# Embedding lookups by one-hot matmul: three tiles a lookup instead of two, one more table looked up, and paced gathers

**Profiler page.** One profiled execution on the slowest core, in us unless ns is written; L12 is line 12 of the kernel. 1 busy time (PEld: TensorE's weight loads), 2 busy tenths in 40 slices (PEclk: granted clock), 3 DMA queues, 4 the chain that ended last, 5 costly groups with the idle time before them and its releaser, 6 DMA issues.

```text
span 367.2 us, 13728 instructions
## 1 busy us (share of the span) xinstructions
PE 343.5 (94%) x6224; PEld 312.8 (85%) x6224; DVE 230.6 (63%) x324; ACT 188.9 (51%) x283; POOL 257.3 (70%) x273
## 2 busy tenths in 40 slices
PE   2997878999999999999999999999999999999976
PEld 1897767989898898989989898888989799898875
DVE  5889988856749194774839385693929378342030
ACT  1288664634646264644638265453746347372723
POOL 5778777777777777777777777777777777777100
PEclk9999998999999999999999999999999999999999
DMA  7992262222222222222222222222222222222000
GB/s 212 262 242 74 61 223 87 61 52 58 69 52 57 56 66 58 55 53 61 64 54 59 54 68 58 54 53 60 64 59 54 54 70 55 54 58 54 14 5 2
DMA packets 11755, 26.84 MB, mean 73 GB/s; under 512 B 4652, under 2 KB 5804, under 8 KB 11570
## 3 DMA queue, kind: packets, MB, share of 16 engines
q0 software_dynamic: 8512, 17.45, 18.7%
q1 hardware_dynamic: 3186, 8.52, 8.1%
HBM read 25.95 MB, written 0.01 MB: 71 GB/s over the span
## 4 chain that ended last, share of the span: by engine, by line
PE 75%; POOL 9%; issue 6%; DMA 3%; ACT 3%; DVE 2%; DVEq 0%; POOLq 0%; ACTq 0%
PE sum_bank L592 30%; PE vec_bank L619 13%; PE work L644 10%; POOL rows L311 9%; PE vec_bank L605 7%; PE work L653 6%; PE work L640 4%; DMA rows<-in_tbl,ids_all 3%; PE id_bank L566 2%; PE work L633 1%; DVE late L356 1%; PE work L659 1%; PE work L729 1%; ACT parts L399 1%; DMA ids_all<-in_ids 1%
## 5 line engine op out<-in xcount | busy, mean ns | idle before, releaser
L311 POOL DMA_INDIRECT rows<-in_tbl,ids_all x266 | 256.5, 964 | 82.9 <-issue 78.6
L346 DVE TENSOR_TENSOR onehot<-id_bank,row_f 125x1024 fp32r<-125x1024 f32 x150 | 174.7, 1219 | 91.9 <-PE sum_bank L592 48.3
L592 PE MATMUL sum_bank<-onehot,parts 125*128 125x256 f32 x1152 | 167.2, 291 | 0.1
L592 PEld LDWEIGHTS sum_bank<-onehot,parts 125*128 125x128 f32 x1152 | 150.5, 191 | 3.8 <-issue 0.3
L426 ACT COPY vecT<-vec_bank 128x512 f32<-128x512 f32 (+1 forms) x74 | 84.9, 1151 | 19.0 <-PE vec_bank L605 18.6
L418 ACT COPY vecT<-sum_bank 128x256 f32<-128x256 f32 x75 | 52.4, 699 | 43.5 <-PE sum_bank L592 28.1
L619 PEld LDWEIGHTS vec_bank<-vecT 128*26 128x26 f32 x4096 | 43.9, 103 | 20.2 <-issue 14.6
L619 PE MATMUL vec_bank<-vecT 128*26 128x26 f32 x4096 | 53.5, 192 | 7.6 <-issue 2.5
L450 ACT ACTIVATE late<-work,w_all 128x256 f32<-128x256 f32 (+1 forms) x50 | 22.8, 458 | 47.4 <-PE work L644 29.8
L435 ACT COPY late<-vec_bank 128x416 f32<-128x416 f32 x32 | 16.2, 506 | 60.1 <-PE vec_bank L619 60.1
L356 DVE STREAM_TRANSPOSE late<-late 128x832 f32<-128x832 f32 x16 | 29.4, 1836 | 25.8 <-ACT late L435 25.8
(11 more groups left out here) (40 smaller groups left out, 104.5 us busy)
## 6 DMA issues: line engine op xcount, KB each, us to landing
rows<-in_tbl,ids_all POOLq DMA_INDIRECT x266, 2.6
late<-in_tbl SPq DMA_DIRECT2D x7, 480.0 KB
w_all<-in_weights SPq DMA_DIRECT2D x1, 1571.0 KB, 7.0
w_all<-in_tbl SPq DMA_DIRECT2D x3, 480.0 KB
xT<-in_dense_t SPq DMA_DIRECT2D x8, 128.0 KB, 2.4
vecT<-in_ids_t SPq DMA_DIRECT2D x1, 256.0 KB, 2.8
late<-in_weights SPq DMA_DIRECT2D x1, 256.0 KB
ids_all<-in_ids SPq DMA_DIRECT2D x1, 208.0 KB, 2.5
```

The source lines that it names most:

```text
L311: nc.gpsimd.indirect_dma_start(rows[:, tile % TD, FG * j + n, :], None, tables[f], bass.IndirectOffsetOnAxis(ids_all[:, tile, f:f + 1], 0) ...
L346: nc.vector.tensor_tensor(onehot[:, use % RING, 0:width, :], bass.AP(got.tensor, got.offset, [got.ap[0], [0, width], [1, DS]]), bass.AP(nu ...
L592: last = nc.tensor.matmul(into_sum, parts[:, k, CH_AT[n] + c0 + c, :], hot, start=first and k == 0, stop=final and k == PARTS - 1)
```

**Starting point.**

- median of 3 runs: 368.64 us (367.72 to 370.09)
- the profiled execution's own time: 369.06 us
- its span: 367.2 us, 13,728 instructions
- TensorE matmul busy: 343.5 us (94%), weight loads 312.8 us
- VectorE / ScalarE / GpSimd busy: 230.6 / 188.9 / 257.3 us
- lookup matmuls (line 592): 1152 of 256 columns
- gathers (line 311): 266

**Computes.**

```python
e = jnp.stack([tbl_0[ids[:, 0]], tbl_1[ids[:, 1]], ..., tbl_25[ids[:, 25]]], axis=1)   # (2048, 26, 128)
sd = jnp.einsum('bfd,bd->bf', e, dense)
ss = jnp.einsum('bfd,bgd->bfg', e, e)
pairs = ss[:, iu, ju]                                    # iu, ju = triu_indices(26, k=1)
z = jnp.concatenate([dense, sd, pairs], axis=1)
h = jnp.maximum(jnp.concatenate([z, dense], axis=1) @ W_top1 + b_top1, 0.0)   # to 512
h = jnp.maximum(h @ W_top2 + b_top2, 0.0)                                     # to 256
y = h @ W_top3                                                                # to 1
```

**Modification.** A table is looked up for three tiles at a time (384 columns), in four packs of two chunks of rows; in the lead-in it is done for one, two or three tiles, and at the end for two. Three tables come in each tile's stage, by turns. Feature 0 is looked up for tiles 4 to 15 and gathered for tiles 0 to 3. The ring of packs has 10 places of 768 numbers instead of 6 of 1024. Ids are spread once for each lookup (up to 384 columns) instead of once for two tables (512). Each group of gathers waits until a number of packs has gone through TensorE. The positions of the other pieces of work between the packs are scaled to 12 packs a tile.

```diff
-TEN_STEPS = [3, 5, 7]
+GATES_AT_FIRST = [[0, 0, 2, 6, 9], [11, 18, 24, 29, 32]]
+GATES = [2, 6, 10, 12, 13]
+SLOTS = 3
+def lookups(tile):
+    one, two, three, rare = [0, 1, 2], [6, 7, 8], [3, 4, 5], [9]
+    if tile < 0:
+        return [(n, (0, 1)) for n in two] + [(n, (0,)) for n in one] + [(n, (0, 1, 2)) for n in three]
+    if tile == TILES - 3:
+        return [(n, (TILES - 2, TILES - 1)) for n in two + three]
+    if tile > TILES - 3:
+        return []
+    tiles = (tile + 1, tile + 2, tile + 3)
+    if tile % 3 == 0:
+        return [(n, tiles) for n in one + (rare if tile else [])]
+    if tile % 3 == 1:
+        return [(n, tiles) for n in two]
+    return [(n, tiles if tile < TILES - 5 else tiles[:2]) for n in three]
...
-    PER = 2
-    RING = 6
+    PER = [2 if len(tiles) == 1 else 4 for n, tiles in USES]
+    RING = 10
...
-    ROWS_AT_FIRST = {3: 0, 6: 1, 9: 2, 12: 3, 13: 4}
-    ROWS_AFTER = {2: 0, 4: 1, 5: 2, 7: 3, 8: 4}
-    TURN_AFTER = RING + 1
+    ROWS_AT_FIRST = {7: 0, 11: 1, 15: 2, 20: 3, 22: 4}
+    ROWS_AFTER = [4, 6, 8, 10, 11]
+    TURN_AFTER = 8
...
+            def gate_at(tile, j):
+                if tile < TD:
+                    return GATES_AT_FIRST[tile][j]
+                return pack_at(tile - TD, 0) + GATES[j] * packs_in(tile - TD) // 12
...
                     if tile >= TD and j == GRAM_AHEAD_OF:
                         pool.wait_ge(vec_filled, gram_at(tile - TD, 1) + 1)
+                    if gate_at(tile, j):
+                        pool.wait_ge(pack_done, gate_at(tile, j))
...
-            def set_pack(d, p):
+            def set_pack(pack):
+                u = use_of(pack)
+                n, tiles = USES[u]
+                width, samples = CH[n] // PER[u], len(tiles) * P
...
-            def drain_sum(d, q):
+            def drain_sum(u, tile):
+                if u == use_at(tile) and tile >= 0:
+                    act.wait_ge(vec_filled, gram_at(tile, 1) + 1)
+                act.wait_ge(pack_done, PACK_AT[u + 1])
...
-            def spread_ids(pair):
+            def spread_ids(u):
+                if u >= 2:
+                    pe.wait_ge(pack_set, PACK_AT[u - 1])
...
                 if h == 0:
-                    pe.wait_ge(sum_drained, sum_at(tile // TD + 1, 0))
+                    pe.wait_ge(sum_drained, use_at(tile))
...
-                    table_step(d + 1, half_packs(d + 1) * t + h)
-                for k in range(2, half_packs(d + 1)):
-                    table_step(d + 1, half_packs(d + 1) * t + k)
+                    table_step(pack_at(tile, 2 * h))
+                    table_step(pack_at(tile, 2 * h + 1))
+                for k in range(4, packs_in(tile)):
+                    table_step(pack_at(tile, k))
```

More of the change, by code:

```diff
@@ L19, with slot @@
 LOOKED_UP = ONEHOT + [SOMETIMES]
-TEN_STEPS = [3, 5, 7]
 LATE_SPLIT = 4
 GRAM_AHEAD_OF = 3
+GATES_AT_FIRST = [[0, 0, 2, 6, 9], [11, 18, 24, 29, 32]]
+GATES = [2, 6, 10, 12, 13]
 SPLIT_AT_FIRST = len(LOOKED_UP) - LATE_SPLIT
[L26 to L30, removed]
+SLOTS = 3
+def slot(tile):
+    return tile % SLOTS
+def lookups(tile):
[12 more added lines that the diff above has]
+    return [(n, tiles if tile < TILES - 5 else tiles[:2]) for n in three]
+USES = [use for tile in range(-1, TILES) for use in lookups(tile)]
+LOOKED_UP_TILES = {n: sorted(tile for m, tiles in USES if m == n for tile in tiles) for n in range(len(LOOKED_UP))}
+assert all(LOOKED_UP_TILES[n] == list(range(TILES)) for n in range(len(ONEHOT)))
 def pair_blocks():
@@ L71, in build @@
     assert all(tables[f].shape[0] == RP * c and c % 2 == 0 for f, c in zip(LOOKED_UP, CH))
-    PER = 2
[L74 to L78, removed]
-    RING = 6
+    WIDE = SLOTS * P
+    PER = [2 if len(tiles) == 1 else 4 for n, tiles in USES]
+    PACK_AT = [sum(PER[:u]) for u in range(len(USES) + 1)]
+    USE_AT = [sum(len(lookups(n)) for n in range(-1, tile)) for tile in range(-1, TILES)]
+    PACK_MAX = max(CH[n] // PER[u] * len(tiles) * P for u, (n, tiles) in enumerate(USES))
+    assert all(CH[n] % PER[u] == 0 for u, (n, tiles) in enumerate(USES))
+    RING = 10
     RAWS = 4
@@ L89, in build, with use_at, pack_at, packs_in @@
     BL = 32
-    ROWS_AT_FIRST = {3: 0, 6: 1, 9: 2, 12: 3, 13: 4}
-    ROWS_AFTER = {2: 0, 4: 1, 5: 2, 7: 3, 8: 4}
-    TURN_AFTER = RING + 1
-    LATE_LAYER1_AFTER = 3
-    PAIRS_AFTER = 6
-    X_AFTER = 7
+    ROWS_AT_FIRST = {7: 0, 11: 1, 15: 2, 20: 3, 22: 4}
+    X_AT_FIRST = 14
+    ROWS_AFTER = [4, 6, 8, 10, 11]
+    TURN_AFTER = 8
+    LATE_LAYER1_AFTER = 5
+    PAIRS_AFTER = 9
+    X_AFTER = 10
     LATE_LOW_AT = {2 * n: SPLIT_AT_FIRST + n for n in range(LATE_SPLIT)}
-    SUM_AFTER = 5
+    SUM_AFTER = 7
     STEP_USES = TD + M1 + M2 + 1
[L102 to L112, removed]
+    def use_at(tile):
+        return USE_AT[tile + 1]
+    def pack_at(tile, k):
+        return PACK_AT[use_at(tile)] + k
+    def packs_in(tile):
+        return PACK_AT[use_at(tile) + len(lookups(tile))] - PACK_AT[use_at(tile)]
+    def use_of(pack):
+        return next(u for u in range(len(USES)) if pack < PACK_AT[u + 1])
+    def after(tile, k):
+        return k * packs_in(tile) // 12
+    def rows_after(tile, k):
+        return [j for j in range(groups(tile + 1)) if after(tile, ROWS_AFTER[j]) == k]
     def groups(tile):
-        return GROUPS - (tile // TD in TEN_STEPS)
+        return GROUPS - (tile in LOOKED_UP_TILES[NT - 1])
     def rows_at(tile, j):
@@ L124, in same_rows @@
         return [n for n in range(tile % TD, tile, TD) if j < groups(n)]
-    def slot(tile):
-        return tile % SLOTS
     def turn_at(tile):
@@ L167, in sem, with use_vec @@
             return ctx.enter_context(nc.semaphore(name))
+        def use_vec(u, v):
+            first, *others = sorted(slot(tile) for tile in USES[u][1])
+            into = vecT[:, first, :, v:v + 1]
+            step = others[0] - first if others else 1
+            return bass.AP(into.tensor, into.offset, [into.ap[0], [step * P * VECS, len(others) + 1], [VECS, P]])
         def step_vec(d, v):
@@ L332, in set_late_low @@
                                         ALU.subtract).then_inc(low_set, 1)
-            def set_pack(d, p):
[L335 to L343, removed]
+            def set_pack(pack):
+                u = use_of(pack)
+                n, tiles = USES[u]
+                width, samples = CH[n] // PER[u], len(tiles) * P
+                c0 = (pack - PACK_AT[u]) * width
+                if pack == PACK_AT[u]:
+                    dve.wait_ge(id_filled, u + 1)
+                if pack >= RING:
+                    dve.wait_ge(pack_done, pack - RING + 1)
                 numbers = row_f[CH[n]][:, c0:c0 + width]
-                got = id_bank[pair % 2][0:RP, half * DS:(half + 1) * DS]
+                got = id_bank[u % 2][0:RP, 0:samples]
                 nc.vector.tensor_tensor(
-                    onehot[:, use % RING, 0:width, :],
-                    bass.AP(got.tensor, got.offset, [got.ap[0], [0, width], [1, DS]]),
-                    bass.AP(numbers.tensor, numbers.offset, [numbers.ap[0], [1, width], [0, DS]]),
+                    onehot[:, pack % RING, 0:width * samples].rearrange("r (c s) -> r c s", c=width),
+                    bass.AP(got.tensor, got.offset, [got.ap[0], [0, width], [1, samples]]),
+                    bass.AP(numbers.tensor, numbers.offset, [numbers.ap[0], [1, width], [0, samples]]),
                     ALU.is_equal).then_inc(pack_set, 1)
@@ L371, in _ @@
             dve.wait_ge(row_f_set, len(heights))
[L372 to L379, removed]
+            for u in range(use_at(0)):
+                for pack in range(PACK_AT[u], PACK_AT[u + 1]):
+                    set_pack(pack)
+                if USES[u][0] < SPLIT_AT_FIRST:
+                    set_low(USES[u][0])
+            for tile in range(TILES - 2):
+                for k in range(packs_in(tile)):
                     if tile == 0 and k in LATE_LOW_AT:
                         set_late_low(LATE_LOW_AT[k])
-                    if d + 1 < STEPS:
-                        set_pack(d + 1, half_packs(d + 1) * t + k)
-                    if k == TURN_AFTER:
+                    set_pack(pack_at(tile, k))
+                    if k == after(tile, TURN_AFTER):
                         turn(tile)
@@ L389, in _ @@
                         nc.vector.tensor_tensor(w1x, w1x, w1x2, ALU.add).then_inc(w1x_summed, 1)
+            turn(TILES - 2)
+            turn(TILES - 1)
         @block.scalar
@@ L411, in copy_x @@
                 nc.scalar.copy(step_vec(d, place(0)), xT[:, d % 2, :].rearrange("p (t s) -> p t s", t=TD)).then_inc(x_copied, 1)
-            def drain_sum(d, q):
[L414 to L419, removed]
+            def drain_sum(u, tile):
+                if u == use_at(tile) and tile >= 0:
+                    act.wait_ge(vec_filled, gram_at(tile, 1) + 1)
+                act.wait_ge(pack_done, PACK_AT[u + 1])
+                nt = len(USES[u][1])
```

(94 more changed lines are left out.)

14 lines of the change are left out of this document (5 added, 9 removed).

**Effect.** The kernel now needs 4.2% more time.

The changed kernel takes 383.69 us (median of 9 runs, 382.42 to 386.95) against 368.95 us (median of 10 runs) for the kernel before: ratio 1.0415, 95% interval 1.0387 to 1.0442.

A forecast was written before the change was run, and what follows sets the result against it. The prediction took TensorE to bound the kernel from about 40 us on. From the 368.95 us before, plus about 1 us of TensorE and less perhaps 3 us at the start, it expected 366.5 us, between 360 and 374.

The forecast's parts named there:

- 1 us of TensorE: Net of TensorE's added columns, fewer matmuls, fewer transposes and more id spreads over the kernel: about +1 us.
- the 1.7 us of VectorE: In the first 55 us, smaller packs with their fixed cost take VectorE an estimated 1.7 us more.
- The sum is TensorE's: From about 40 us on TensorE bounds the kernel, busy 44.4 of 45 us; GpSimd is the runner-up.
- the chain of waits runs through GpSimd only at the start: GpSimd holds the chain only where a gather of tile 0 landed after 7.5 us.
- Feature 0's price: Six more looked-up tiles add 12,288 columns, 5.1 us of TensorE; six fewer transposes give back up to 0.9 us.
- 272 fewer matmuls give back 3.3 us: Over all lookups, fewer but wider matmuls save TensorE 3.3 us, at 12 ns fixed per matmul.
- the forecast's two terms: TensorE's lookups: 5.1 us added by feature 0's columns, 3.3 us given back by fewer matmuls.
- The other branch: If the weight load hides wholly behind 384 columns, TensorE's net is -3 us instead of about +1 us.
- At the start ... worth perhaps 3 us: TensorE idles 12.4 of the first 55 us; holding back tile 1's gathers frees DMA engines, worth perhaps 3 us.
- The strongest way to slower: Each tile's pair products wait for the previous tile's last drain, VectorE's packs being slow: half a microsecond a tile, 375 us.
- Smaller packs cost as forecast: On VectorE, each pack carries 150 ns of fixed cost in 1219 ns, so smaller packs cost more in sum.

The follow-up runs named there:

- two-tile kernel: The kernel before, two tiles a lookup; for this run feature 0 was looked up for tiles 4 to 15 like the change: 371.93 us, ratio 1.0083.

**Why the prediction was wrong.**

The forecast was 366.5 us, 360 to 374; measured were 383.69 us, beyond the range. The 366.5 us come out as the time before, plus 1 us of TensorE, less 3 us at the start; the 1.7 us of VectorE that the forecast named are not in them.

**The main cause.** Three things make up the 15.1 us between the two traces (the last stretch, behind tile 13's stage, is 1.1 us shorter).

- The lead-in (all before the first pair product) and tile 0's stage (from there to tile 1's pair products) take 8.2 us longer. Most of it is this: three-tile packs and table splits stand in VectorE's order right before the matmuls that TensorE is to do next, and TensorE idles 5.4 us more. With nothing but the wide lookups put before the narrow ones in the lead-in, the first pair product started at 39.9 us instead of 44.4 us and the kernel took 380.20 us. That is the part which an experiment shows; the wait in tile 0's stage is read from the trace, and with a table split moved behind three more packs most of it stayed (2.81 of 3.05 us). The other part is the lead-in's lookups: 48 matmuls of 128 columns and 48 of 384 in place of 96 of 256 are 2.4 us more at the measured 112, 177 and 120 ns, in either order.
- Feature 0's six additional tiles cost 5.3 us (378.40 us with them taken back alone); by stages they are the 4.3 us of tiles 1 to 12.
- Tile 13's stage takes 3.7 us longer.

In return the steady stages (tiles 1 to 12) gained nothing: 251.3 us before, and 251.2 us with three-tile lookups and feature 0 for as many tiles as before, although lookups worth 16 matmuls of 256 columns had moved from them to tile 13's stage. With the order mended, a table split moved later and feature 0 taken back, the kernel took 373.63 us.

**"The sum is TensorE's": right for the steady stages, wrong as a sum for the whole.** There TensorE is busy 98% of the time (250.6 of 255.6 us), and GpSimd's fewer gathers and its waits change nothing: without the waits the kernel took 382.94 us. The forecast's reading that the chain of waits runs through GpSimd only at the start was wrong, it does so again up to a gather that landed at 115.1 us; it had no consequence. Feature 0's price, 5.1 us for 12,288 columns less up to 0.9 us of transposes, was measured as 5.3 us. In the two-tile kernel the same addition cost only 3.0 us (3.7 us in its steady stages, by the trace).

**"272 fewer matmuls give back 3.3 us": mis-sized.** The forecast took 12 ns a matmul as fixed. Measured are 17 ns above the column time at 384 columns (177 ns against 160) and 59 ns at 128 columns (112 against 53). The lookups come to 688 x 177 + 144 x 120 + 48 x 112 ns = 144.4 us against 1152 x 120 ns = 138.2 us: 6.2 us more, where the forecast's two terms made 1.8 us. The other branch, that the weight load hides wholly behind 384 columns, is not seen either; its -3 us do not follow from the forecast's own figures, by which 688 times 12 ns would take 8.3 us off and leave about -7 us. The Trainium skill, "TensorE: Matmul & The Clock Gate", section "Back-to-back issue gap", gives an isolated gap of N / 2.4 + 2.5 ns, which it holds to be too much at large N in a stream with weight loads; by an estimate it is 162.5 ns at 384 columns and 109 ns at 256. The trace shows 177 and 120 ns, so here it is not too much but short by 11 to 15 ns.

**"At the start ... worth perhaps 3 us": the step that failed most.** TensorE's idle time at the start was put down to the DMA engines, and holding back gathers was to give some of it back, less 1.7 us of VectorE. A wait of 1.8 us for a gather did go, but in its place TensorE was held by the table splits and packs of VectorE, in order: it waited 1.99 us and 1.04 us, each ending 0.1 us after a split, and 3.05 us for a pack in tile 0's stage, which stood behind the split of feature 0's table, for which VectorE itself had waited 2.27 us for ScalarE. The forecast added up VectorE's work there, but not when it could be done. Up to the first pair product VectorE's busy time rose by 1.7 us (32.2 against 30.5 us), and the pair product came 6.2 us later: VectorE stood idle 6.6 us early on for ids, which had been spread for two tables at once and were now spread for one, and had its widest packs last. One of TensorE's waits cost more than its length: after 1.9 us without a matmul the granted clock was 0.53 for 3.55 us, and 12 matmuls took 3.88 us instead of 2.1 us. Behind the 3.05 us the clock stayed full.

**"The strongest way to slower": the right engine, the wrong place.** VectorE was priced at 3.8 us for four packs against 2.8 us of TensorE, and measured at 3.55 us (0.89 us from pack to pack). The forecast spread the loss over all tiles, half a microsecond each, 375 us, by pair products that wait for the last drain of the lookups. No such wait shows in the steady stages: there TensorE waits neither for that drain nor for a pack. The loss is where TensorE has little but lookups to do: in the lead-in, in tile 0's stage, and in tile 13's, which looks up six tables for two tiles (96 matmuls; 80 before). There the ids of only two lookups fit into their two banks, and VectorE stood idle 8.23 us for the next:

```profile
331.55 5.47 DVE L384 TENSOR_TENSOR onehot<-id_bank,row_f 125x512 fp32r<-125x512 f32 x9 [8.23 <-PE id_bank L607]
```

Only two lookups' packs, eight, could be set in advance; TensorE came to the last of them at 333.4 us. Then VectorE needed 0.61 us a pack where TensorE needs 0.48 us for its four matmuls, besides the work on the pair products, and TensorE waited for it 0.69 us at 340.59 us. Of the 3.7 us about 1.9 us are the 16 more matmuls at 120 ns. The rest hangs on the ids: with every lookup's ids spread earlier this stage took 21.76 us instead of 23.5, and TensorE idled 0.3 us of it instead of 1.6.

Smaller packs cost as forecast. The Trainium skill, "VectorE: DVE Perf Modes", section "The TRN2 errata", has (N + 151) / 0.96 ns for an fp32 add of two tensors, by which a pack of 768 numbers takes an estimated 957 ns and one of 512 takes 691 ns; the traces show 951 and 683 ns for the comparison, so the page agrees within about 1%.

**Open.** What TensorE's additional idle time in the steady stages comes from (2.7 us with the mended order and feature 0 for as many tiles as before): 1.3 us of it are waits for ScalarE's drains of transposed rows, for the others the trace names nothing. And how much of the loss is the lower clock: a lead-in without the dip came in one of three traces with the same lookups there. More banks for the first ids did not shorten the lead-in (380.71 us with the order mended, against 380.20 us), and spreading every lookup's ids earlier cost 11 us as a whole, since TensorE then waited 15.1 us for banks that VectorE had not yet read out.

**What to carry to other kernels.**

Batching work into wider pieces moves the fixed cost of the feeding engine into bigger, later lumps: price it in the steady stages, and again wherever the consumer has nothing else to do, by writing down the feeder's order and the latest moment at which each piece is needed. An engine's sum of work says little there; the same work in another order was worth 3.5 us here. Count how far each engine may run ahead in pieces of the new size: a buffer that held two tables' ids and now holds one's halves the lead though the number of buffers is unchanged. And compare stages only after counting what work each now holds: an unchanged time can hide work that has moved elsewhere.

**What the runs showed of the hardware.**

A lookup matmul with a 128-column weight load took 112 ns at 128 moving columns, 120 ns at 256 and 177 ns at 384: below 256 columns hardly anything is saved, and above it the price is nearly that of the columns. And a pause of 1.9 us on TensorE was followed by 3.55 us at a granted clock of 0.53, while a pause of 3.05 us in the same trace was followed by 3.5 us at 1.00: which pause costs the clock could not be told from its length.
